# Five gate/up weight tiles in the ring instead of four, and half the GpSimd DMA scratch

## The diff under test

The ring grows from 14336 columns (four gate/up items, or seven of the others) to 17920 (five, or eight of the others), and the places of all items in it change with that. The number of semaphore sets (`SPOTS`), which is also how far back `earlier` looks, grows from 8 to 12. The scratch space for the DMA descriptors that GpSimd makes goes from 16 KB to 8 KB per partition. The schedule functions are the same; `REFILL`, the table that says behind which item's activation a refill is issued, follows from the ring.

```diff
-RING = 7 * 2 * D
-SPOTS = 8
+RING = 5 * 7 * 512
+SPOTS = 12
...
 def build_program():
-    nc = bass.Bass("TRN2", target_bir_lowering=False)
+    nc = bass.Bass("TRN2", target_bir_lowering=False, dynamic_dma_scratch_size=8192)
```

## The program it belongs to

```
def _L0_ffn_ref(x, w_gate, w_up, w_down):        # int32 weights, scaled by 1/127
    gate = jnp.einsum('bsd,hd->bsh', x, wg)
    up = jnp.einsum('bsd,hd->bsh', x, wu)
    h = jax.nn.silu(gate) * up
    return jnp.einsum('bsh,dh->bsd', h, wd)

x = x + 0.5 * ffn(layernorm(x))
x = x + attn(layernorm(x))      # q, v, EMA scan over tokens, layernorm, gate, Wo
x = x + 0.5 * ffn(layernorm(x))
```

## The kernel as it stood

| | before |
|---|---|
| time, median of 3 runs | 4667.7 us (4666.07 to 5282.45) |
| profiled execution, span of its slowest core (5) | 4663.3 us |
| spans of the 8 cores | 4641.8 to 4663.3 us |
| granted TensorE clock, each core | 0.992 to 0.995 |
| TensorE matmul busy | 4520.6 us (97%) |
| VectorE busy | 3229.6 us (69%) |
| ScalarE busy | 1243.6 us (27%) |
| DMA moved | 761.72 MB, mean 163 GB/s |
| refills RNG<-wgu_b | 348 of 896 KB, median 6.6 us from issue to landing |

### One profiled run, no edit

The page is one execution under the profiler, slowest core; times in us unless marked ns, Lnnn a source line. Parts: engine busy times, 40 slices in busy tenths (PEclk is TensorE's granted clock), DMA queues, the critical chain, the costliest instruction groups (busy, mean ns, idle before and its releaser), DMA issues.

```text
span 4663.3 us, 70619 instructions; the slowest of 8 cores (4641.8 to 4663.3 us)
## 1 busy us (share of the span) xinstructions
PE 4520.6 (97%) x21528; PEld 2054.6 (44%) x21528; DVE 3229.6 (69%) x5581; ACT 1243.6 (27%) x2103; POOL 87.8 (2%) x138
## 2 busy tenths in 40 slices
PE   7998899999999999999999999999999999999999
PEld 3443344444444444444444444544444444444444
DVE  3565567777778775677767867677777786667765
ACT  2011123222222213422222221432222222232222
POOL 1000000000000000000000000000000000000000
PEclk9999999999999999999999999999999999999999
DMA  9667563465755542457575553255756554334644
GB/s 137 145 145 198 141 175 105 165 211 181 210 180 175 192 135 79 149 177 207 176 215 178 173 175 111 69 186 187 206 181 196 179 165 155 107 97 159 196 163 152
DMA packets 258476, 761.72 MB, mean 163 GB/s; under 512 B 21312, under 2 KB 115520, under 8 KB 257600
## 3 DMA queue, kind: packets, MB, share of 16 engines
q10 hardware_dynamic: 94464, 532.19, 34.2%
q1 hardware_dynamic: 132320, 137.97, 10.0%
q0 software_dynamic: 31328, 87.04, 10.0%
HBM read 687.39 MB, written 123.21 MB: 174 GB/s over the span
## 4 chain that ended last, share of the span: by engine, by line
PE 89%; DMA 6%; DVE 2%; issue 1%; ACT 1%; SPq 0%; ACTq 0%; DVEq 0%; POOL 0%; POOLq 0%
PE BANK L881 42%; PE BANK L928 21%; PE BANK L838 14%; PE BANK L1034 5%; PE BANK L851 3%; DMA RNG<-wgu_b 3%; PE BANK L890 3%; DMA RNG<-wgu 1%; DMA XSM<-xb 1%; DMA wgu_b<-RNG 1%; PE BANK L816 1%; PE BANK L829 1%; DMA xb<-XSM 0%; ACT R L1164 0%; SPq L673 0%
## 5 line engine op out<-in xcount | busy, mean ns | idle before, releaser
L881 PE MATMUL BANK<-XN,RNG 128*128 128x512 bf16 x5568 | 1330.5, 381 | 30.9 <-DMA RNG<-wgu_b 29.4
L881 PE MATMUL BANK<-R,RNG 128*128 128x512 bf16 x4176 | 1024.1, 380 | 23.0 <-DVE BANK L1528 20.5
L881 PEld LDWEIGHTS BANK<-XN,RNG 128*128 128x128 bf16 x5568 | 543.3, 98 | 705.2 <-issue 64.3
L838 PE MATMUL BANK<-XN,RNG 128*128 128x512 bf16 x3072 | 674.1, 379 | 0.0
L928 PE MATMUL BANK<-WD,H 128*128 128x512 bf16 x2784 | 641.4, 380 | 18.1 <-ACT R L1164 8.4
L881 PEld LDWEIGHTS BANK<-R,RNG 128*128 128x128 bf16 x4176 | 405.1, 98 | 532.2 <-issue 55.9
L928 PE MATMUL BANK<-WD,R 128*128 128x512 bf16 x2088 | 486.8, 380 | 24.6 <-DVE R L1596 23.2
L838 PEld LDWEIGHTS BANK<-XN,RNG 128*128 128x128 bf16 x3072 | 297.8, 98 | 347.6
L1115 ACT ACTIVATE R<-BANK 128x512 f32<-128x512 f32 x348 | 207.8, 597 | 901.2 <-PE BANK L881 901.1
L928 PEld LDWEIGHTS BANK<-WD,H 128*128 128x128 bf16 x2784 | 270.7, 98 | 356.0 <-issue 36.3
L1528 DVE TENSOR_TENSOR BANK<-BANK,R 128x512 f32<-128x512 f32 x348 | 242.1, 696 | 201.5 <-PE BANK L881 197.2
(11 more groups left out here) (98 smaller groups left out, 3098.0 us busy)
## 6 DMA issues: line engine op xcount, KB each, us to landing
RNG<-wgu_b ACTq DMA_DIRECT2D x348, 896.0 KB, 6.6
WD<-wd_b ACTq DMA_DIRECT2D x196, 768.0 KB, 8.5
xb<-XSM SPq DMA_DIRECT2D x76, 512.0 KB, 3.8
XSM<-xb SPq DMA_DIRECT2D x304, 128.0 KB, 6.4
o<-X POOLq DMA_DIRECT2D x30, 1024.0 KB, 7.3
RNG<-wvq_b ACTq DMA_DIRECT2D x56, 512.0 KB, 4.0
wgu_b<-RNG SPq DMA_DIRECT2D x24, 896.0 KB, 8.1
RNG<-wgu POOLq DMA_DIRECT2D x36, 512.0 KB, 11.5
```

The source lines that it names most:

```text
L838: mm = t.matmul(out, w[:, 128 * k:128 * (k + 1)], XN[u][:, T * k + 512 * g:T * k + 512 * (g + 1)], start=(k == 0), stop=(k == KC - 1))
L881: mm = t.matmul(out, w[:, 128 * k:128 * (k + 1)], x, start=(k == 0 and j in FIRST), stop=(k == 3), skip_group_check=(j not in FIRST))
```

## Timing with the edit

New time over old: 0.987, so faster.

The changed kernel took 4606.02, 4604.6 and 4614.08 us. The ratio to the kernel before is 0.987 (95% interval 0.9841 to 0.9899), that is 61 us less than 4667.7 us; 28 us less, 4640 us, had been predicted, and 4618 us was the low end of the range.

A forecast was written before the change was run, and what follows sets the result against it. TensorE, busy 97% of the span, was taken to bound the kernel, with only its 142.7 us of idle time to win. Sum: 4667.7 - 26 - 5 + 2 + 1 = 4639.7, about 4640 us, range 4618 to 4670.

The forecast's parts named there:

- source of the burst: Gate/up refills on the chain: one took 16.87 us from issue to landing, behind down weights in the same queue.
- the backlog comes in bursts: Steady stretch: DMA engines are busy only 0.61, so the backlog is one of bursts and can be prefetched away.
- 6.1 us of lead: Steady part: a fifth tile lets a refill go out about 6.1 us earlier, more than the longest wait of 3.2 us.
- the price of a refill wait: Steady part: 26 of the 29.4 us that TensorE waits for gate/up refills were taken as gone.
- the matmuls unchanged: Whole kernel: the matmuls, the activations and the VectorE work stay unchanged.
- The first pass: Of 12.2 us waiting for casts, the 60 to 120 us part stays (DMA share 1.06); slack may give 5 us.
- The charges: 2 us for earlier refills moving into urgent stretches such as the exchange; 1 us for smaller scratch holding back GpSimd.
- The slower side: Cast waits threefold to 36.6 us, exchange wait of 20.5 us doubled, 20 us won: about 4693 us; over 2% slower 0.02.

## Looking back

### Why the prediction was right in its direction and wrong in its size

The main cause of the measured gain is the lead of the gate/up refills, which are the loads of one tile's weights into the ring: they go out four items ahead of their use instead of three. With every other part of the change kept and only the steady refills issued where the kernel before issues them, the ratio to before was 0.9972 instead of 0.987, about 47 of the 61 us. The rest is the same lead in the first passes: with only the casts held back as by the ring of four, the ratio was 0.9913. The two parts taken alone sum to 1.45% where the whole is 1.3%, which is within their intervals.

**What makes a refill late, and why a tile of lead covers it: mechanism right, source of the burst wrong.** The prediction said that the engines have room on average, that the backlog comes in bursts, and that 6.1 us of lead beats a longest wait of 3.2 us. On the core that was compared 29.4 us of named waits became none. The trace of before gives the slack in one burst (start us, us, engine, line):

```profile
1046.78 0.33 ACTq L1072 DMA_DIRECT2D RNG<-wgu_b  x1
...
1052.82 0.33 ACTq L1072 DMA_DIRECT2D RNG<-wgu_b  x1
...
1061.64 1.02 PE L881 MATMUL BANK<-XN,RNG 128*128 128x512 bf16 x4 [1.38 <-DMA RNG<-wgu_b]
...
1069.94 1.02 PE L881 MATMUL BANK<-XN,RNG 128*128 128x512 bf16 x4 [2.09 <-DMA RNG<-wgu_b]
```

The refill issued at 1046.78 us was wanted at 1060.26 us, 13.5 us later, and was not there. One tile more makes 19.5 us (an estimate: 13.5 and one tile of 6.05 us). The slowest landing of a refill between 600 and 4500 us was 17.7 us before and 16.4 us after on this core. In the changed kernel only core 1 has one slower than 19.5 us, 19.8 us, and only core 1 still waits for refills, 0.8 us in all. So the refills are still slow there, but in time.

The source of the burst is not the one that the prediction named. It put the slow landing of 16.87 us down to down weights in the same queue. In the kernel before, with the x loads of the later sequences thinned to 64 of 1024 columns and the down weights as they were, the refills of 16 to 18 us left the chain, the named waits fell from 29.4 to 8.0 us, and the time fell to 4635.78 us (ratio 0.994). The x loads come through GpSimd's queue, the refills through ScalarE's. The Trainium skill, "DMA: Bandwidth & Descriptors", section "Queues, rings and completion order", says that a DMA engine takes turns, packet by packet, between the queues that have work for it. The landings here agree with it: a median of 14.9 us in the stretch from 1034 to 1080 us, and of 6.9 us with thin x loads.

**The term that was mis-sized: the price of a refill wait.** The prediction took only the 142.7 us of idle time as something to be won and held the matmuls unchanged, so its sum took 26 us for 29.4 us of named waits. That step failed. On the core compared the steady part won 48.6 us, where 28.5 us of the named waits lie:

- 36.0 us are idle time of TensorE. 28.5 us of it are the refill waits, 4.9 us are waits for VectorE at L1528 (5.2 us in four before, 0.3 us after), and 2.6 us are small waits and gaps.
- 12.5 us are matmul busy time: the same matmuls ran faster.

The trace of before shows where, after a wait of 2.61 us for a refill, and after one of 3.12 us for VectorE (start us, us, engine, line):

```profile
1290.07 1.89 PE L881 MATMUL BANK<-R,RNG 128*128 128x512 bf16 x8
1291.80 1.03 PE L881 MATMUL BANK<-XN,RNG 128*128 128x512 bf16 x4
1295.44 1.02 PE L881 MATMUL BANK<-XN,RNG 128*128 128x512 bf16 x4 [2.61 <-DMA RNG<-wgu_b]
1296.30 1.48 PE L881 MATMUL BANK<-R,RNG 128*128 128x512 bf16 x4
1297.58 3.17 PE L881 MATMUL BANK<-XN,RNG 128*128 128x512 bf16 x8
1300.58 1.67 PE L881 MATMUL BANK<-R,RNG 128*128 128x512 bf16 x7
...
2758.73 1.87 PE L881 MATMUL BANK<-R,RNG 128*128 128x512 bf16 x4 [3.12 <-DVE BANK L1528]
2760.39 3.62 PE L881 MATMUL BANK<-XN,RNG 128*128 128x512 bf16 x8
2763.80 1.36 PE L881 MATMUL BANK<-R,RNG 128*128 128x512 bf16 x4
```

Eight matmuls take 1.73 us from start to start at full clock (1290.07 to 1291.80), but 3.00 us behind the refill wait (1297.58 to 1300.58), and four take 1.28 instead of 0.86 us: 1.7 us lost behind one wait. The granted clock of the window that holds this:

```profile
1290.00:1300.00 10.00, 7.39 (x28) 2.90 (x26) 3.37 (x5) 2.27 (x5) 0.00 (x0) 0.84 1.04 269
```

Before the change, windows of 10 us with a granted clock below 0.94 stand near 1290, 1940, 2200, 2750 and 3340 us, all but that at 2750 us behind a refill wait; after it, there is none from 500 us to 4590 us. For a part of such a window the clock is at its lower level, 1.2 GHz in place of 2.4 GHz: the eight matmuls from 2760.39 to 2763.80 us take 3.41 us, 426 ns each, where they take 216 ns at full clock. The Trainium skill, "TensorE: Matmul & The Clock Gate", section "Part 1: The HAM clock gate", gives these two levels for the clock gate. The trace agrees with it by that factor of two.

Read in the same way, the four stretches behind refill waits cost 1.5 to 1.7 us each, 6.6 us together, and the one behind the VectorE wait 2.8 us. A smaller part of the busy time is not the clock: neighbouring matmuls overlap (379 ns long, 216 ns apart), each gap ends one overlap of 163 ns, and 17 gaps make 2.8 us (an estimate). That accounts for 12.2 of the 12.5 us.

Not all of the 48.6 us hangs on the refill waits. The waits for VectorE at L1528 did not come back when the steady refills were made late again (0.3 us there, with 31.4 us of refill waits), so neither the 4.9 us nor the 2.8 us of slow matmuls behind the longest of them is shown to hang on the refills. As a mean over the eight cores the steady part won 43.1 us for 28.9 us of named waits. With the steady refills late again 41.5 us came with 30.7 named us, and with thin x loads in the kernel before 32.1 us went with 22.3 named us. A named us of such waits is worth 1.35 to 1.5 us here, not 0.9 as the sum had it. In each of the three comparisons the busy time moved with the waits, by 10.2, 11.2 and 8.7 us as means. A run that keeps the waits and takes away the slow clock was not made, so the split within the extra rests on reading the traces.

**The first pass: too small, by a wrong reading of a full stretch.** The prediction gave 5 us, since from 60 to 120 us the DMA share is 1.06 and an earlier issue could not help there. It won 11.9 us on the core compared, and 9.7 us as a mean over the eight. In the kernel before GpSimd's queue, which issues in order, stands still from 9 to 44.8 us at the cast of the fifth tile, whose place the first tile still holds. GpSimd's DMA issues before:

```profile
8.71 0.57 POOL L596 DMA_DIRECT2D WD<-wdown  x1
44.75 0.70 POOL L584 DMA_DIRECT2D RNG<-wgu  x1 [35.48 <-PE BANK L851]
```

After, on the same core:

```profile
8.71 0.57 POOL L596 DMA_DIRECT2D WD<-wdown  x1
9.27 0.70 POOL L584 DMA_DIRECT2D RNG<-wgu  x1
9.96 0.57 POOL L596 DMA_DIRECT2D WD<-wdown  x1
46.63 0.70 POOL L584 DMA_DIRECT2D RNG<-wgu  x1 [36.10 <-PE BANK L851]
```

One cast and one down-weight block move into a stretch where the engines had room (DMA share over the first 60 us 0.80 before, 0.88 after). The stretch behind stays as full as it was, but more of the weights are already there, and TensorE is busy for all of it instead of 54.70 of 60 us. With the casts alone held back it is busy for 54.86 us again.

**The charges: not needed.** 2 us were charged for refills that get in the way of the exchange of normalised rows, and 1 us for the scratch. TensorE's longest wait behind that exchange was 15.4 us before and 14.8 us after. With the scratch halved alone the times were 4654.92, 4662.1 and 4680.14 us, with all of the refill waits in place (the kernel before: 4653 to 4675 us); that bounds its cost only loosely. What it does is make room: the ring takes 7168 bytes more per partition, and the scratch gives back 8192. The Trainium skill, "SBUF — State Buffer", section "SBUF size: 192, 224, or 256?", puts 16 KiB of each partition down to this scratch and leaves about 208 KiB. The kernel's large tiles sum to 206 KiB before and 213 KiB after. No run here tried the ring of five with the whole scratch.

**The slower side.** Threefold waits for casts because of the smaller scratch, the main part of a forecast of 4693 us, did not come: they were 12.2 us before, 13.3 us with the scratch halved alone and 1.1 us in the changed kernel. That forecast also doubled 20.5 us as the wait for the exchange; those were five waits, and the exchange had 15.4 us of them.

### What to carry to other kernels

Price a wait of a busy TensorE by what hangs on it, not by its length alone: read the granted clock and the durations of the matmuls right behind the longest waits, for here 29 named us stood for 43 us, as means over the eight cores. Read the price from several cores: on one of them 28.5 named us stood beside 48.6 us, part of which came from elsewhere. When the DMA share of a stretch is full, look at the stretch ahead of it: an in-order queue that stands still while the engines have room is what made the full stretch late here, and one more buffer cured it. For the lead of a prefetch compare the time from issue to use with the slowest landings (13.5 us against up to 17.7 us here, with a median of 6.6 us), and take away other queues' traffic in turn to learn which of it is the burst.

### What was not expected of the hardware

The granted clock fell behind waits as short as 2.03 us (0.83 over 3340 to 3350 us, a wait of 0.71 us 8 us ahead of it), 2.61 us (0.84 over 1290 to 1300 us) and 2.90 us (0.83 over 2200 to 2210 us), in a kernel whose TensorE is 97% busy. Length alone does not tell which wait will do it: behind waits of 2.09 us at 1069.94 us, 2.42 us at 2431.59 us and 3.24 us at 3567.93 us the clock stayed at 1.00. So the rule of a slow stretch from about 2.6 us on, which I had assumed for one of the runs, does not hold.

With the refills three items ahead, a refill issued 0.86 us later still did not land later by as much: the waits on cores 0 to 3 summed to 124.3 us with the later issue and to 130.0 us without. That the traffic of the burst then sets the landing is a reading, and no run tests it.
